# A mixture-of-experts stage in two rounds: the stages between the rounds laid beside the expert loops of the other round

### What does this kernel compute?

```python
x = x + ln(attn0(ln(x)))        # 16 heads of 8, causal
x = x + ln(moe(ln(x)))          # 16 experts of width 64, top 2, and one shared
x = x + ln(attn1(ln(x)))        # 16 heads of 8, not causal, with biases
x = x + ln(mlp(ln(x)))          # three blocks, dequantised weights with low-rank parts

def moe(x):
    r = sigmoid(x @ gate_w + gate_b)
    v, idx = top_k(r, 2);  v = v / v.sum(-1)
    every = einsum('bsei,eid->bsed', silu(x @ wg[e]) * (x @ wu[e]), wd)
    return x + mlp(x, shared_wg, shared_wu, shared_wd) + (v * take(every, idx)).sum(experts)
```

### What does the change do?

The two stages between the expert loops are cut into pieces. The projection out, norms and routing of round 1 are done beside the experts of round 0 (`enter_second`), and the turn back, norms, projections and splits of round 0 beside the experts of round 1 (`leave_first`). Each engine runs a generator of pieces; before a piece it yields the number of the unit at which it stands. TensorE does its pieces between the products up of unit n and the product down of unit n - 1, ScalarE ahead of the silu of unit n, VectorE behind the multiplications of unit n. All pieces of TensorE share bank 7, which is copied to SBUF or read in place before the next one. Round 1 has its normed and turned input and its result in other buffers (`flat[0]`, `flat[1]`), the norms of these stages are applied by ScalarE alone, and the sums into x are done by GpSimd alone. What leads into round 0 and what follows the experts of round 1 stay as before.

```diff
+class Beside:
+
+    def __init__(self, work):
+        self.work = work
+        self.unit = next(work)
+
+    def reach(self, n):
+
+        while self.unit is not None and self.unit <= n:
+            self.unit = next(self.work, None)
 
 
...
         h1 = [Pr[2][:, 2 + s, :] for s in range(2)]
         h2 = [Pr[3][:, s, :] for s in range(2)]
-        yT = qk[:, 0, :]
+        xTs = [xT, flat[0]]
+        yT = [qk[:, 0, :], flat[1]]
 
...
             stage_values(pool, at1, a_evac, pj1)
-            for it in range(ROUNDS):
-                if it:
-                    add_branch(pool, pj1.norm, pj1.added, it)
-                add_branch(pool, nE, m_added, it)
-                third_parts(pool, spB, it)
+
+            def add_all(pool, nm, added, it):
+                for u in range(CH):
+                    s = nm.done[u // 2]
+                    pool.wait_ge(s.handle, s.at(it, u % 2 * 4 + 4))
+                    pool.tensor_tensor(xr(it, 4 * u, 4), xr(it, 4 * u, 4), yl[:, 4 * u:4 * u + 4, :], ALU.add)\
+                        .then_inc(added.handle, 1)
+
+            add_all(pool, pj1.norm, a_added, 1)
+            add_all(pool, nE, m_sum, 0)
+            third_parts(pool, spB, 0)
+            add_branch(pool, nE, m_added, 1)
+            third_parts(pool, spB, 1)
             stage_values(pool, at2, s_v, pj2)
...
@@ -650,6 +677,15 @@
                     act.activation(dst(j), src(j), ACT.Identity, scale=rstd[:, j:j + 1], bias=nmr[:, j:j + 1])\
                         .then_inc(nm.done[1].handle, 1)
 
+            def norm_chunk(act, nm, it, u, src, dst):
+
+                if u == 0:
+                    act.wait_ge(nm.chain.handle, nm.chain.at(it + 1, 0))
+                    act.activation(bears_act[:], eps_col[:], ACT.Copy)
+                for j in range(4 * u, 4 * u + 4):
+                    act.activation(dst(j), src(j), ACT.Identity, scale=rstd[:, j:j + 1], bias=nmr[:, j:j + 1])\
+                        .then_inc(nm.done[u // 2].handle, 1)
+
...
-                act.activation(sg[:], wgt[:], ACT.Sigmoid)\
-                    .then_inc(g_sig.handle, 1)
-
+            def one_bank_copy(act, dst, turned, n, out):
+
+                act.wait_ge(turned.handle, turned.at(0, n))
+                act.activation(dst, bank[7], ACT.Copy).then_inc(out.handle, 1)
+
+            flat_yl = yl[:].rearrange("p j d -> p (j d)")
+
+            def enter_second(act):
+
+                for u in range(CH):
+                    yield u + 2
+                    one_bank_copy(act, flat_yl[:, cols(u)], pj1.done, CH + u + 1, a_out)
+                for u in range(CH):
+                    yield 12 + u
+                    norm_chunk(act, pj1.norm, 1, u, yl_tile, yl_tile)
+                for u in range(CH + 1):
+                    yield 21 + u
+                    if u < CH:
+                        norm_chunk(act, nM, 1, u, lambda j: xr(1, j), xn_tile)
+                    if u:
+                        one_bank_copy(act, xTs[1][:, cols(u - 1)], tM.turned, CH + u, tM.ready)
+                yield 28
+                act.wait_ge(g_biased.handle, g_biased.at(1, 1))
+                act.activation(sg[:], wgt[:], ACT.Sigmoid).then_inc(g_sig.handle, 1)
+
+            def queries_keys(act, it, u, side, src, last):
+
+                s, b = ((SCALE, bq_scaled[:]), (1.0, bqkv[:, 1:2]))[side]
+                act.activation(qk[:, side, cols(u)], src, ACT.Identity, scale=s, bias=b)
+                ins = act.activation(parts[:, 0, side, cols(u)], src, ACT.Identity, scale=s, bias=b)
+                if last is not None:
+                    ins.then_inc(last.handle, 1)
+
+            def leave_first(act):
+
+                for u in range(CH):
+                    yield u + 1
+                    one_bank_copy(act, flat_yl[:, cols(u)], m_back, u + 1, m_out)
+                for u in range(CH):
+                    yield 9 + u
+                    norm_chunk(act, nE, 0, u, yl_tile, yl_tile)
+                for u in range(CH + 1):
+                    yield 18 + u
+                    if u < CH:
+                        norm_chunk(act, nS, 0, u, lambda j: xr(0, j), xn_tile)
+                    if u:
+                        one_bank_copy(act, xT[:, cols(u - 1)], tS.turned, u, tS.ready)
+                for u in range(CH):
+                    for side in range(2):
+                        yield 23 + 3 * u + side
+                        act.wait_ge(s_one.handle, s_one.at(0, 3 * u + side + 1))
+                        queries_keys(act, 0, u, side, bank[7], (s_q_read, s_first)[side])
+
+            turn_copy(act, tM, 0)
+            act.wait_ge(g_biased.handle, g_biased.at(0, 1))
+            act.activation(sg[:], wgt[:], ACT.Sigmoid).then_inc(g_sig.handle, 1)
+            for it, work in enumerate((enter_second, leave_first)):
                 def silu(n):
                     rows = P if n % (EP + 1) else I
...
@@ -757,19 +841,20 @@
                     act.wait_ge(g_turned.handle, g_turned.at(it, u + 1))
                     act.activation(wgtT[:, cols(u)], bank[2 + u].bitcast(bf16)[:, 0:CW], ACT.Copy)\
                         .then_inc(g_wT.handle, 1)
+                beside = Beside(work(act))
                 for n in range(1, NU):
+                    beside.reach(n)
                     silu(n)
-                norm(act, nE, it, bank_tile, yl_tile)
-                norm(act, nS, it, lambda j: xr(it, j), xn_tile)
-                turn_copy(act, tS, it)
-                act.wait_ge(spB.stored.handle, spB.stored.at(it, 0))
-                for u in range(CH):
-                    act.wait_ge(s_proj.handle, s_proj.at(it, u + 1))
-                    o = 0 if u % 2 == 0 else 3
-                    for side, s, b in ((0, SCALE, bq_scaled[:]), (1, 1.0, bqkv[:, 1:2])):
-                        act.activation(qk[:, side, cols(u)], bank[o + side], ACT.Identity, scale=s, bias=b)
-                        last = act.activation(parts[:, 0, side, cols(u)], bank[o + side], ACT.Identity, scale=s, bias=b)
-                    last.then_inc(s_first.handle, 1)
+                beside.reach(2 * NU)
+            norm(act, nE, 1, bank_tile, yl_tile)
+            norm(act, nS, 1, lambda j: xr(1, j), xn_tile)
+            turn_copy(act, tS, 1)
+            act.wait_ge(spB.stored.handle, spB.stored.at(1, 0))
+            for u in range(CH):
+                act.wait_ge(s_proj.handle, s_proj.at(0, u + 1))
+                o = 0 if u % 2 == 0 else 3
+                for side in range(2):
...
+                c = cols(u)
+                dve.tensor_tensor(qk[:, :, c], qk[:, :, c], parts[:, 0, :, c], ALU.subtract).then_inc(sp_.chain.handle, 1)
+                yield
+                dve.wait_ge(sp_.chain.handle, sp_.chain.at(it, 2 * u + 1))
...
                 for u in range(CH):
                     if values is not None:
                         values(dve, it, u)
-                    dve.wait_ge(first.handle, first.at(it, u + 1))
-                    c = cols(u)
-                    for n, op in enumerate((
-                            lambda: dve.tensor_tensor(qk[:, :, c], qk[:, :, c], parts[:, 0, :, c], ALU.subtract),
...
+            def enter_second(dve):
+
+                for u in range(CH):
+                    yield u
+                    if u == 0:
+                        dve.wait_ge(pj1.loaded.handle, pj1.loaded.at(1, 2 * CH * 16))
+                    dve.tensor_tensor(pj1.ctxn[1][:, cols(u)], pj1.ctxb[1][:, cols(u)], pj1.denb[1][:, cols(u)], ALU.mult)\
+                        .then_inc(pj1.ctx.handle, 1)
+                yield 4
+                for i, _ in enumerate(moments(dve, pj1.norm, 1, yl_tile, lambda u: dve.wait_ge(a_out.handle, a_out.at(0, u + 1)))):
+                    yield 5 + i
+                yield 13
+                for i, _ in enumerate(moments(dve, nM, 1, lambda j: xr(1, j),
+                                              lambda u: dve.wait_ge(a_added.handle, a_added.at(0, u + 1)))):
+                    yield 14 + i
+                yield 26
+                for i, _ in enumerate(weights(dve, 1)):
+                    yield 28 + i
+
+            def leave_first(dve):
+
+                yield 1
+                for i, _ in enumerate(moments(dve, nE, 0, yl_tile, lambda u: dve.wait_ge(m_out.handle, m_out.at(0, u + 1)))):
+                    yield 2 + i
+                yield 10
+                for i, _ in enumerate(moments(dve, nS, 0, lambda j: xr(0, j),
+                                              lambda u: dve.wait_ge(m_sum.handle, m_sum.at(0, u + 1)))):
+                    yield 11 + i
+                for u in range(CH):
+                    yield 24 + 3 * u
+                    biased_values(dve, 0, u)
+                    yield 25 + 3 * u
+                    for _ in split_chunk(dve, spB, 0, s_first, u):
+                        yield 26 + 3 * u
+
+            dve.wait_ge(at1.v_staged.handle, at1.v_staged.at(PAIRS, 0))
+            for _ in weights(dve, 0):
+                pass
```

(187 more changed lines are left out.)

43 lines of the change are left out of this document (27 added, 16 removed).

### Where does the old version spend its time?

How to read it: one execution, slowest core, us unless ns; L and a number is a source line. 1 busy time by engine, 2 the same in 40 slices (tenths; PEclk the granted TensorE clock), 3 DMA queues, 4 the chain that set the end, 5 groups by cost and what they waited for, 6 DMA issues and landing times. The chain is left out here.

```text
span 1747.5 us, 37187 instructions
## 1 busy us (share of the span) xinstructions
PE 1463.5 (84%) x14368; PEld 604.4 (35%) x14376; DVE 1371.8 (79%) x2117; ACT 1135.5 (65%) x2294; POOL 313.0 (18%) x672
## 2 busy tenths in 40 slices
PE   3479999999999798449955799999999999998555
PEld 2235555555554343324431122222222222233322
DVE  3758888888887445754468899999999999976876
ACT  3418888888887221431231499999999999986253
POOL 4312222222222000200002021211211211220000
PEclk9759999999999899669976699999999999999778
DMA  4341111111120100130004010110111111101000
GB/s 96 105 112 35 36 37 39 41 40 42 55 60 9 52 0 1 27 67 16 0 1 64 15 30 25 31 28 24 34 26 27 38 37 42 40 6 52 25 0 24
DMA packets 103317, 62.91 MB, mean 36 GB/s; under 512 B 73409, under 2 KB 79633, under 8 KB 103153
## 3 DMA queue, kind: packets, MB, share of 16 engines
q1 hardware_dynamic: 91760, 52.73, 12.0%
q0 software_dynamic: 9808, 6.66, 1.9%
q10 hardware_dynamic: 1584, 1.26, 0.3%
HBM read 39.84 MB, written 19.92 MB: 34 GB/s over the span
## 5 line engine op out<-in xcount | busy, mean ns | idle before, releaser
L931 DVE TENSOR_REDUCE negm<-wide 128x1 f32<-128x1024 f32 (+3 forms) x896 | 942.0, 1103 | 108.2 <-PE wide L1121 80.5
L681 ACT ACTIVATE Pr<-bank 128x512 f32<-128x512 f32 (+3 forms) x1792 | 893.5, 552 | 116.5 <-PE bank L1121 53.5
L1195 PE MATMUL bank<-Pr,Vop 128*32 128x256 f32 (+1 forms) x6912 | 546.1, 376 | 27.1 <-ACT cst L689 26.3
L1141 PE MATMUL wide<-Kop,Qop 48*128 48x512 bf16 (+3 forms) x1792 | 526.9, 374 | 46.5 <-DVE negm L931 39.2
L1173 PE MATMUL bank<-Qop,Kop 51*128 51x512 bf16 (+3 forms) x1984 | 535.2, 342 | 13.2 <-issue 6.9
L1173 PEld LDWEIGHTS bank<-Qop,Kop 51*128 51x128 bf16 x1984 | 138.8, 93 | 334.2 <-ACT Pr L681 256.4
L1195 PEld LDWEIGHTS bank<-Pr,Vop 128*32 128x32 f32 x6912 | 142.2, 108 | 262.3 <-ACT Pr L681 122.7
L572 POOL DMA_DIRECT2D ctxT<-cst x256 | 139.6, 559 | 155.3 <-ACT cst L689 153.7
L1141 PEld LDWEIGHTS wide<-Kop,Qop 48*128 48x128 bf16 x1792 | 118.7, 94 | 91.6 <-DVE negm L931 65.6
L542 POOL TENSOR_TENSOR mp<-negm,nought 128x16 bf16<-128x16 f32 x64 | 13.8, 216 | 722.4 <-DVE negm L931 722.4
L1121 PE MATMUL wide<-corner,corner_eye 64*128 64x64 bf16 x1024 | 110.0, 193 | 0.0
(11 more groups left out here) (217 smaller groups left out, 1405.3 us busy)
## 6 DMA issues: line engine op xcount, KB each, us to landing
ctxT<-cst POOLq DMA_DIRECT2D x256, 18.0 KB, 2.0
scr_0q<-parts SPq DMA_DIRECT2D x4, 768.0 KB, 3.9
scr_0k<-parts SPq DMA_DIRECT2D x4, 768.0 KB, 5.3
Qop<-scr_0q SPq DMA_DIRECT2D x64, 48.0 KB
Kop<-scr_0k SPq DMA_DIRECT2D x64, 48.0 KB
parts<-ctxT SPq DMA_DIRECT2D x12, 256.0 KB, 3.3
parts<-rden SPq DMA_DIRECT2D x12, 256.0 KB, 3.5
scr_1q<-parts SPq DMA_DIRECT2D x64, 48.0 KB, 2.3
```

The costliest lines, as they stand in the source:

```text
L681: act.activation(by_head(Pr[kt % 4])[:, a, c:c + n], at.bank[e][:, 0:n], ACT.Exp)\
L931: dve.tensor_reduce(negm[u % 2][:, heads[0]:heads[-1] + 1, qt], src, AX.X, ALU.max, negate=True)\
L1141: last = pe.matmul(w[:, 0:m], Qop[u][rows, tok(qt)], Kop[u][rows, c:c + m], start=True, stop=not diag)
L1195: last = pe.matmul(pv[32 * k:32 * k + 32, lo * P:hi * P], Vop[u][:, kt, a, :], by_head(Pr[kt % 4])[:, a, c:c + (hi - lo) * P], start=kt == ...
```

### What were the times without the change?

| what | us |
|---|---|
| median of 3 runs | 1757.35 (1754.3 to 1760.56) |
| profiled execution | 1749.28 |
| its span | 1747.5 |
| TensorE busy | 1463.5 (84%) |
| VectorE busy | 1371.8 (79%) |
| ScalarE busy | 1135.5 (65%) |
| GpSimd busy | 313.0 (18%) |

### Did it help?

Run time went down by 3.8%.

The kernel after the change takes 1691.99 us (median of 4 runs, 1691.01 to 1692.05) where the kernel before takes 1758.95 us on the same chip (1754.3 to 1766.06). The ratio is 0.9615, with a 95% interval from 0.9581 to 0.9648: 67 us less. The forecast was 1706 us with a range from 1694 to 1722, so the direction was right and the gain larger than the range allowed.

The account below looks back on a forecast made before the run. TensorE was taken to bound the expert loops, and nothing the stretches between them. The gain summed as 84 - 23 + 4 - 12 = 53 us, less 1 or 2, giving 1706 us, range 1694 to 1722.

Parts of the forecast that it names:

- TensorE sets the pace of the loops: In the expert loops TensorE is the full engine: busy for 104.1 of the first loop's 107.2 us.
- the stages between them, about 84 us: Between the expert loops, stretches of 42.4 and 41.8 us where no engine sets the pace; both would go under the loops.
- TensorE's share: TensorE's work from between the loops, added to the full engine: 25 us at full clock, less about 2, so 23 us.
- 12 us taken away for new stalls: In the expert loops, about 12 us of the gain lost to handshakes, VectorE's overruns and the sigmoid among the silus.
- one bank with its handshakes: In the loops, each piece has only bank 7 and a handshake; part of the about 12 us for stalls.
- VectorE's pieces that overrun its gap: In the loops, the routing chain and the 2.64 us subtract overrun VectorE's gap; part of the about 12 us.
- the sigmoid: In the expert loops the sigmoid stands among the silus; part of the about 12 us for stalls.
- the subtract that took 2.64 us beside GpSimd: Among VectorE's longest pieces, expected to overrun its gap in the loops; part of the about 12 us.
- the warm start: The second loop starts on a warm engine with its routing ready, giving some 4 us more.
- the late stores: First round's stores start late in the second loop, ending just before the second attention needs the second round's; little comes back.
- the base of the sum: The kernel time from which the forecast gain of 53 us, less 1 or 2, was taken to reach 1706 us.
- the slower case of the forecast: 29 TensorE pieces stall about 2 us each and late stores hold the second attention 10 us: about 1765 us; slower 0.03.

### Why the gain came, and why it was larger than forecast

The main cause of the measured outcome is that 85.8 us of stages, in which TensorE was busy for 36 us, left the path and came back as little more than TensorE's own time: the two loops grew by 22.7 us together. Between the end of the first routing and the last sum of the second expert loop the kernel before took 302.5 us and the kernel after 239.3. With the pieces held back to the ends of both loops, and all else as in the change, the kernel took 1797.53 us instead of 1691.99, slower than before; with one half held back it took 1735.36, with the other 1751.41. The overlap is the whole gain, and it also pays for the 38 us that the new code loses without it.

- Right: that TensorE sets the pace of the loops, and that the stages between them, about 84 us, can be laid under them. They were 85.8.
- Right: TensorE's share is added to the loops in full. The forecast of 23 us came from its busy time between the loops scaled by the granted clock. By the distance of the units it is 24.4: 8.9 for the entering (four projections at about 0.89, four turns at 0.44, the logits 3.57) and 15.5 for the leaving. Taken against loops that had no pieces, the first grew by 10.5 us and the second by 15.0 (106.75 to 121.72). With the leaving pieces done twice the loop took 13.7 us more and the kernel 15.2 by the medians; the second copy of the values costs 0.93 us where the first is put at 1.28, so up to 1.4 us of the 24.4 may be waiting and not work.
- Wrong, and the step that failed: 12 us taken away for new stalls, by one bank with its handshakes, VectorE's pieces that overrun its gap, and the sigmoid. Against loops without pieces both together grew by 25.5 us where TensorE's own pieces are 24.4, so all stalls together are about 1 us, and at most 2.5 with the share of the values that may be waiting. One stall is seen: VectorE's routing chain overruns its gap at its end, where three units take 9.29 us instead of 8.37. Another 0.65 us is the clock: the first projection out still stands at a low granted clock (0.51 up to 595.2 us, 1.00 behind it), and its eight products take 1.74 us, where those of the next unit take 1.05. With 8.9 for the pieces this makes the 10.5 us of the first loop. With the statistics done twice VectorE had 11.3 us more to do in the loops, and they took 0.6 us more: its gap of 1.38 us holds eight statistics but for 0.07 us. That TensorE's pieces cause no waits may be due to their place, since a piece between the products up and the product down gives the silu and the multiplications that much more time; no run moved them elsewhere, so this is argued and not shown. The sigmoid brought two table loads of 1.28 us each between silus and cost nothing: the two units around it took 6.36 us against 5.71 for the same two in the kernel before, but the next one took 2.54 against 3.18, which makes 8.90 against 8.89 us. The Trainium skill, ScalarE: Activation LUTs, What ACT_TABLE_LOAD costs, gives about 1.283 us for such a load, with which the trace agrees. It adds a drain of about 1.38 us for every switch, which the trace does not show: the load starts at 677.87 us, right behind a silu of 0.59 us from 677.26, and the sigmoid starts at 679.17.
- Wrong in that term too: the subtract that took 2.64 us beside GpSimd. Beside the experts it takes 1.22 us, since the pieces put GpSimd's third part at another time. GpSimd then runs beside the experts' multiplications, and one that starts at 805.23 us, while GpSimd works from 803.67 to 805.80, still takes 0.69 us. The Trainium skill, SBUF — State Buffer, Who interferes with whom, says that VectorE contends with a GpSimd instruction that reads SBUF where VectorE's has two inputs in SBUF, and not with at most one outside its two-port modes, which a tensor_tensor does not have; the subtract has two, the multiplication has one in PSUM, and both durations agree with it.
- Nearly right: the warm start, put at 4 us, was 2.8 (109.54 us for the second loop before, 106.75 with no pieces beside it).
- Right: the late stores give nothing back. From the second loop's last sum to the copy of the first maxima it is 90.05 us after and 90.33 before. The room left in the queue between the last store and the first use of the maxima is 4.9 us, where the kernel before had 13.6 (965.3 to 978.9).
- Missed: the base of the sum. The terms were read from one profile of 1749.28 us and taken from the median of 1757.35. The stages of the change were 63.1 us shorter by the first profile of the kernel before and 65.5 by the second (304.8 against 239.3 us between the same events); the rest of the 67 us is where the change does nothing, and there the profiles of the kernel before differ by 11 us among themselves. Correcting the stall term alone gives 1757.35 - 63 = 1694 us, at the lower edge of the range. With all terms as measured in the first profile, 85.8 - 25.5 + 2.8, the sum is 63.1 us.
- A slip in the slower case of the forecast: 29 stalls of 2 us and 10 us at the second attention, put into the same sum, give about 1762 us and not 1765. Neither came.

### What carries over to other kernels?

Where a loop is full on one engine and the others have gaps, stages that lie between such loops can be laid into it at the price of their work on the full engine, and nothing for the rest, in a loop that is double-buffered as this one is, with each piece placed where its input should have been ready for a unit; no run took away either of these, so that they are needed is not shown. Price such a change by the full engine's work in the moved stages at the clock of the loop; don't add a stall for each handshake without a row that shows one, and look for a chain longer than its engine's gap, which here cost 0.9 us. Before a small difference is read from two profiles, profile the first kernel twice.

### What did the runs show of the hardware?

- Two profiles of the kernel before differ by 13.3 us, and where they differ TensorE is not full. The 85.7 us from 500 us to the first loop (clock 0.92) took 90.5 in the second profile (0.82), the 85.80 us between the loops (0.69) took 88.65 (0.66), and the last 125.7 us (0.79) took 131.9 (0.78), for the same instructions. The loops, at 0.95 to 0.97, agreed within 0.6 us.
- The kernel before varied from 1754.3 to 1766.06 us in four runs, the one after, which has a long stretch less of that kind, from 1691.01 to 1692.05. That the stretch makes the difference is not shown: the kernel after with the statistics done twice, which has no such stretch either, varied from 1689.08 to 1696.2.
- Statistics over 128 elements cost VectorE about 0.2 us each in a row, doubled or not: eight of them and the two multiplications fit into a unit of 2.86 us.
